# Counting tokens per expert with two products, and adding the second-layer biases to the residual early

## The edit

- The counts: VectorE adds up the choices of a partition's eight token tiles in three doubling sums (`by_two`, `by_four`, `chosen_sum`), and TensorE makes two products of 8 columns per sequence in place of nine of 72 to 8 columns. One more VectorE sum builds `place`.
- The biases: the products into `ps_z` come right after the gates are transposed. VectorE multiplies each half by `gb` and adds it to the residual `x1` (two operations on 128x512 per half). The first combining step reads only gathered rows, as a `tensor_scalar`. `gates_t` needs two buffers in place of five, and the ring of first-layer weights shrinks from 15 to 13.
- The start: the input's load is issued ahead of `wmod`'s, the statistics of sequence 0 come ahead of the modulation on VectorE, and ScalarE waits for the modulation only where it first uses it. TensorE's own wait for it stays ahead of its first transpose.
- The whole table of ticks is another one (its first lines, and what stands for `b2`, are shown).

```diff
-BEGIN = [0, 225, 446, 673, 892, 1123, 1346, 1576]
-BEGIN_EXPERTS = [0, 240, 484, 730, 981, 1217, 1444, 1688]
...
+BEGIN = [0, 245, 484, 727, 966, 1209, 1452, 1692]
+BEGIN_EXPERTS = [0, 285, 535, 798, 1061, 1328, 1605, 1873]
...
-      "gat_7": 1035, "b2_0": 941, "b2_1": 1067, "fin_0": 1171, "fin_1": 1189, "store_0": 1363,
...
+      "gat_7": 1092, "b2_0": 569, "b2_1": 689, "fin_0": 1171, "fin_1": 1228, "store_0": 1328, "store_1": 1376,
...
-EXPERTS = ("w", "xg", "xsT", "l1", "l2", "oev", "ost", "gat", "b2", "comb", "fin", "store")
...
+EXPERTS = ("w", "xg", "xsT", "l1", "l2", "oev", "ost", "gat", "comb", "fin", "store")
...
-        chosen = sb("chosen", [P, (J + 1) * E], F32R)
+
+
+        chosen, by_two, by_four = (sb(f"chosen_{n}", [P, (n + J) * E]) for n in (1, 2, 4))
+        chosen_sum = sb("chosen_sum", [P, (1 + J) * E], F32R)
...
-        gates_t = [sb(f"gates_t{i}", [J * E, P]) for i in range(LAG)]
+        gates_t = [sb(f"gates_t{i}", [J * E, P]) for i in range(2)]
+        bias = sb("bias", [P, JC, D])
...
-        W_RING, XG_RING, XS_RING, HID_RING, O_RING = 15, 3, 2, 2, 2
+        W_RING, XG_RING, XS_RING, HID_RING, O_RING = 13, 3, 2, 2, 2
...
+            stage(0, "load", 0)
             sp.dma_start(wmod_f, wmod).then_inc(s_w["mod"], 16)
-            stage(0, "load", 0)
...
-                    pos = of("prefix", b)[:, 0:(J + 1) * E]
-                    pe.matmul(pos, before[:, :], chosen[:, :], start=True, stop=False)
-                    for k in range(1, J + 1):
-                        last = pe.matmul(pos[:, k * E:], every[:, :], chosen[:, 0:(J + 1 - k) * E], start=False,
-                                         stop=(k == J))
+
+                    for k, sums in enumerate((before, every)):
+                        last = pe.matmul(of("prefix", b)[:, k * E:(k + 1) * E], sums[:, :], chosen_sum[:, J * E:], start=True,
+                                         stop=True)
...
-                    if 2 * b + n >= 1:
-                        pe.wait_ge(s_first, J * b + n * JC)
-                    pe.matmul(ps_z[:, :], gates_t[b % LAG][:, :], b2_f[:, n * CT:(n + 1) * CT], start=True, stop=True)\
+                    if b + n >= 1:
+                        pe.wait_ge(s_bias, CH * b + n)
+                    pe.matmul(ps_z[:, :], gates_t[i][:, :], b2_f[:, n * CT:(n + 1) * CT], start=True, stop=True)\
                         .then_inc(s_b2, 1)
...
+                    if b == 0 and n == 0:
+                        act.wait_ge(s_mod, 3)
...
-                    if b >= LAG:
-                        act.wait_ge(s_b2, CH * (b - LAG + 1))
-                    act.activation(gates_t[b % LAG][:, :], of("gT", b)[0:J * E, 0:P], ACT.Copy).then_inc(s_gt, 1)
+                    if b >= 2:
+                        act.wait_ge(s_b2, CH * (b - 1))
+                    act.activation(gates_t[i][:, :], of("gT", b)[0:J * E, 0:P], ACT.Copy).then_inc(s_gt, 1)
...
-            act.wait_ge(s_mod, 3)
...
-                step(b, 12, dve.tensor_tensor(chosen[:, 0:J * E], hot[:, 0, :], hot[:, 1, :], ALU.add))
+                step(b, 12, dve.tensor_tensor(chosen[:, E:], hot[:, 0, :], hot[:, 1, :], ALU.add))
+                step(b, 13, dve.tensor_tensor(by_two[:, 2 * E:], chosen[:, E:], chosen[:, 0:J * E], ALU.add))
+                step(b, 14, dve.tensor_tensor(by_four[:, 4 * E:], by_two[:, 2 * E:], by_two[:, 0:J * E], ALU.add))
+                step(b, CHOSEN, dve.tensor_tensor(chosen_sum[:, E:], by_four[:, 4 * E:], by_four[:, 0:J * E], ALU.add))
...
-                put(dve.scalar_tensor_tensor(place[:, :].rearrange("p (j e) -> p j e", e=E), by_tile(base[:, :]), float(P),
-                                                prefix[:, 0:J * E].rearrange("p (j e) -> p j e", e=E), ALU.mult, ALU.add))
+                put(dve.scalar_tensor_tensor(row[:, :], base[:, :], float(P), prefix[:, 0:E], ALU.mult, ALU.add))
                 soft_done(4)
                 soft(dve.tensor_reduce(z[:, :], power[:, 0:J * E].rearrange("p (j e) -> p j e", e=E), AX_X, ALU.add))
                 put_done(5)
-                put(dve.tensor_tensor(picked[:, :, :], hot[:, :, :], place[:, :].unsqueeze(1).to_broadcast([P, TOP, J * E]),
-                                         ALU.mult))
+                put(dve.tensor_tensor(place[:, :].rearrange("p (j e) -> p j e", e=E),
+                                      chosen_sum[:, 0:J * E].bitcast(F32).rearrange("p (j e) -> p j e", e=E), by_tile(row[:, :]),
+                                      ALU.add))
...
+                elif kind == "b2":
+
+                    dve.wait_ge(s_b2, CH * b + n + 1)
+                    if b + n >= 1:
+                        dve.wait_ge(s_x1b, CH * b + n)
+                    dve.tensor_tensor(bias[:, :, :], ps_z[:, :].rearrange("p (j d) -> p j d", d=D),
+                                      gb[:, b, :].unsqueeze(1).to_broadcast([P, JC, D]), ALU.mult).then_inc(s_bias, 1)
+                    dve.wait_ge(s_bias, CH * b + n + 1)
+                    dve.tensor_tensor(x1[b % LAG][:, half, :], x1[b % LAG][:, half, :], bias[:, :, :], ALU.add).then_inc(s_x1b, 1)
                 elif kind == "comb":
-                    c = n // JC
                     dve.wait_ge(s_gat[n], 16 * TOP * (b + 1))
-                    if n % JC == 0:
-                        dve.wait_ge(s_b2, CH * b + c + 1)
-                        if b >= 1:
-                            dve.wait_ge(s_y, CH * (b - 1) + c + 1)
+                    if n % JC == 0 and b >= 1:
+                        dve.wait_ge(s_y, CH * (b - 1) + n // JC + 1)
                     g = gate2[b % LAG]
-                    dve.scalar_tensor_tensor(u[:, n, :], og[:, 0, n, :], g[:, 0, n:n + 1],
-                                             ps_z[:, n % JC * D:(n % JC + 1) * D], ALU.mult, ALU.add).then_inc(s_first, 1)
+                    dve.tensor_scalar(u[:, n, :], og[:, 0, n, :], g[:, 0, n:n + 1], None, ALU.mult).then_inc(s_first, 1)
...
+                    dve.wait_ge(s_x1b, CH * b + n + 1)
...
+            for c in range(CH):
+                stage(0, "stat1", c)
...
-            schedule(stage)
+            schedule(lambda b, kind, n: None if (b, kind) == (0, "stat1") else stage(b, kind, n))
```

More of the change, by code:

```diff
@@ L35 @@
 FAR = -3e38
-BEGIN = [0, 225, 446, 673, 892, 1123, 1346, 1576]
-BEGIN_EXPERTS = [0, 240, 484, 730, 981, 1217, 1444, 1688]
-AT = {"load": -195, "zero": 135, "stat1_0": -125, "stat1_1": -101, "pow1": -73, "app1_0": -63, "app1_1": -57,
[19 rows of a table removed]
-EXPERTS = ("w", "xg", "xsT", "l1", "l2", "oev", "ost", "gat", "b2", "comb", "fin", "store")
+BEGIN = [0, 245, 484, 727, 966, 1209, 1452, 1692]
+BEGIN_EXPERTS = [0, 285, 535, 798, 1061, 1328, 1605, 1873]
+AT = {"load": -196, "zero": 245, "stat1_0": -141, "stat1_1": -115, "pow1": -114, "app1_0": -58, "app1_1": -16,
[19 rows of a table added]
+EXPERTS = ("w", "xg", "xsT", "l1", "l2", "oev", "ost", "gat", "comb", "fin", "store")
 BY_TICK = sorted((at + (BEGIN_EXPERTS if name.partition("_")[0] in EXPERTS else BEGIN)[b], b, k, name)
@@ L164, in adaln_moe_kernel @@
         gates = sb("gates", [P, J, E])
-        gates_t = [sb(f"gates_t{i}", [J * E, P]) for i in range(LAG)]
+        gates_t = [sb(f"gates_t{i}", [J * E, P]) for i in range(2)]
+        bias = sb("bias", [P, JC, D])
         gate2 = [sb(f"gate2_{i}", [P, TOP, J]) for i in range(LAG)]
         over = sb("over", [P, E, E])
-        n_tiles, base, ends = sb("n_tiles", [P, E]), sb("base", [P, E]), sb("ends", [P, E])
+        n_tiles, base, row, ends = (sb(n, [P, E]) for n in ("n_tiles", "base", "row", "ends"))
         place = sb("place", [P, J * E])
@@ L225, in adaln_moe_kernel @@
         s_gat = [sem(f"s_gat{j}") for j in range(J)]
-        s_b2, s_first, s_comb, s_fin = sem("s_b2"), sem("s_first"), sem("s_comb"), sem("s_fin")
+        s_b2, s_bias, s_x1b = sem("s_b2"), sem("s_bias"), sem("s_x1b")
+        s_first, s_comb, s_fin = sem("s_first"), sem("s_comb"), sem("s_fin")
         s_y = sem("s_y")
         s_store = [sem(f"s_store{c}") for c in range(CH)]
-        CHOSEN, SLOTTED, OWNED, SOFT = 12, 12, 15, 11
+        CHOSEN, SLOTTED, OWNED, SOFT = 15, 13, 16, 11
         ROUTE = CHOSEN + OWNED
@@ L731, in place_and_soften @@
                 prefix = of("prefix", b)
-                many = prefix[:, J * E:(J + 1) * E].unsqueeze(2).to_broadcast([P, E, E])
+                many = prefix[:, E:2 * E].unsqueeze(2).to_broadcast([P, E, E])
                 def put(ins):
@@ L772, in place_and_soften @@
                 put_done(6)
+                put(dve.tensor_tensor(picked[:, :, :], hot[:, :, :], place[:, :].unsqueeze(1).to_broadcast([P, TOP, J * E]),
+                                      ALU.mult))
+                put_done(7)
                 put(dve.tensor_reduce(pos[:, :], picked[:, :, :].rearrange("p k (j e) -> p (k j) e", e=E), AX_X, ALU.add))
@@ L775, in place_and_soften @@
                 soft(dve.tensor_scalar(total[:, :], total[:, :], 1.0, None, ALU.add))
-                put_done(7)
+                put_done(8)
```

(13 more changed lines are left out.)

## What the kernel has to compute

```python
h = _layernorm(x) * (1 + ca) + sa          # sa, ca, ga, sb, cb, gb = silu(c) @ wmod
x = x + ga * attn(h)                       # linear attention, heads of 16
h = _layernorm(x) * (1 + cb) + sb
logits = h @ Wg + bg
vals, idx = top_k(softmax(logits / 5), 2)
gates = scattered vals / (sum(vals) + 1e-9)
out_e = gelu(h @ W1[e] + b1[e]) @ W2[e] + b2[e]
x = x + gb * sum_e gates[e] * out_e
```

## Baseline

| | |
|---|---|
| median of 3 runs | 496.46 us (495.05 to 497.1) |
| profiled execution | 495.53 us, span 493.7 us, granted TensorE clock 0.913 of full |
| PE busy | 419.6 us (85%), 2824 matmuls |
| DVE busy | 311.7 us (63%) |
| ACT busy | 300.1 us (61%) |
| POOL busy | 301.4 us (61%) |
| chain that ended last | PE 42%, POOL 27%, issue 9%, DVE 9%, ACT 6%, DMA 4% |

### One profiled run, no edit

One profiled execution on the slowest core, in us unless ns is written; L12 is line 12 of the kernel. 1 busy time (PEld: TensorE's weight loads), 2 busy tenths in 40 slices (PEclk: granted clock), 3 DMA queues, 4 the chain that ended last, 5 costly groups with the idle time before them and its releaser, 6 DMA issues.

```text
span 493.7 us, 9831 instructions
## 1 busy us (share of the span) xinstructions
PE 419.6 (85%) x2824; PEld 351.4 (71%) x2824; DVE 311.7 (63%) x1094; ACT 300.1 (61%) x805; POOL 301.4 (61%) x293
## 2 busy tenths in 40 slices
PE   2578788699999999999999999989997999699410
PEld 2354475388889889887988798869887889499200
DVE  3387899585768577959787789866870712222423
ACT  1454553468689777758686878585737677376100
POOL 0320138527524887766787878877787777747571
PEclk9997968788999998899899999998998999889755
DMA  7900402384576663757275946664667689768412
GB/s 234 314 27 2 170 6 74 109 292 136 168 222 201 203 195 91 217 159 235 76 216 175 286 138 179 198 194 117 199 199 224 181 264 299 253 191 244 124 51 65
DMA packets 72263, 85.54 MB, mean 173 GB/s; under 512 B 9930, under 2 KB 53074, under 8 KB 71954
## 3 DMA queue, kind: packets, MB, share of 16 engines
q1 hardware_dynamic: 56674, 54.95, 37.1%
q0 software_dynamic: 8192, 16.79, 11.8%
q10 hardware_dynamic: 7344, 13.17, 7.3%
HBM read 53.40 MB, written 31.47 MB: 172 GB/s over the span
## 4 chain that ended last, share of the span: by engine, by line
PE 42%; POOL 27%; issue 9%; DVE 9%; ACT 6%; DMA 4%; POOLq 0%; ACTq 0%
POOL og L673 14%; POOL x_sort L663 10%; PE ps_o L488 8%; PE ps_hid L474 8%; PE bank L366 4%; ACT xn L516 4%; POOL rstd L639 3%; PE bank L400 3%; DVE stats L684 2%; DMA og<-o_sort,slots 2%; PE bank L435 2%; PE bank L379 2%; PE bank L394 2%; PE ps_x L462 2%; PE ps_z L495 2%
## 5 line engine op out<-in xcount | busy, mean ns | idle before, releaser
L663 POOL DMA_INDIRECT x_sort<-xn,slots x128 | 137.0, 1070 | 44.8 <-issue 35.7
L673 POOL DMA_INDIRECT og<-o_sort,slots x128 | 128.0, 1000 | 47.9 <-issue 38.2
L601 ACT ACTIVATE hid<-ps_hid,w 128x128 f32<-128x128 f32 x368 | 105.8, 374 | 40.3 <-PE ps_hid L474 35.3
L488 PE MATMUL ps_o<-w_f,hid 128*128 x736 | 102.8, 285 | 4.9 <-ACT o_s L609 3.4
L474 PEld LDWEIGHTS ps_hid<-xs_t,w 128*128 128x128 f32 x736 | 93.8, 196 | 12.7 <-issue 7.5
L474 PE MATMUL ps_hid<-xs_t,w 128*128 128x128 f32 x736 | 101.8, 282 | 0.8 <-ACT xs_t L591 0.8
L488 PEld LDWEIGHTS ps_o<-w_f,hid 128*128 128x128 f32 x736 | 93.1, 198 | 11.2 <-issue 10.9
L639 POOL TENSOR_TENSOR rstd<-var_eps,minus_half 128x8 f32<-128x8 f32 x16 | 29.1, 1817 | 86.1 <-DVE var_eps L694 85.9
L892 DVE SCALAR_TENSOR_TENSOR u<-og,gate,ps_z 128x128 f32<-128x128 f32 x64 | 21.7, 341 | 53.6 <-DMA og<-o_sort,slots 42.1
L366 PE MATMUL bank<-wqkvg_f,h 128*128 128x384 f32 x128 | 50.8, 519 | 4.3 <-ACT v L541 2.9
L836 DVE TENSOR_TENSOR qk_cos<-bank,rope_f 128x256 f32<-128x256 f32 x64 | 26.7, 417 | 32.0 <-PE bank L366 31.9
(11 more groups left out here) (127 smaller groups left out, 648.8 us busy)
## 6 DMA issues: line engine op xcount, KB each, us to landing
w<-in_w_all SPq DMA_DIRECT2D x184, 129.0 KB, 3.5
o_sort<-o_s ACTq DMA_DIRECT2D x48, 256.0 KB
xg<-x_sort SPq DMA_DIRECT2D x40, 256.0 KB, 4.2
x_sort<-zero SPq DMA_DIRECT2D x24, 256.0 KB, 4.1
xs<-in_x SPq DMA_DIRECT2D x8, 512.0 KB, 4.0
out<-y SPq DMA_DIRECT2D x16, 256.0 KB
x_sort<-xn,slots POOLq DMA_INDIRECT x128
og<-o_sort,slots POOLq DMA_INDIRECT x128
```

What stands on the lines that cost most here:

```text
L488: last = pe.matmul(ps_o[:, m % GROUP, :], hid[k % HID_RING][:, m % 2, h, :], second.rearrange("p e f -> p (e f)"), start=(h == 0), stop=(h ...
L601: last = act.activation(hid[k % HID_RING][:, m % 2, h, :], ps_hid[k % 2][:, m % 2, h, :], ACT.Gelu, bias=w[:, HID + h:HID + h + 1])
L663: pool.indirect_dma_start(x_sort[b % SORTS], bass.IndirectOffsetOnAxis(ap=at, axis=0), xn2[i][:, n, :], None).then_inc(s_scat[b % SORTS], 16)
L673: pool.indirect_dma_start(og[:, k, n, :], None, o_sort[i], bass.IndirectOffsetOnAxis(ap=at, axis=0)).then_inc(s_gat[n], 16)
```

## On the chip

The edit saved 2.8% of the run time.

The changed kernel took 482.33 us (479.37 to 487.56) beside 495.75 of before: a ratio of 0.9715, 95% interval 0.9645 to 0.9785. Measured once more, with six runs beside eleven new ones of before, it took 485.22 us beside 493.9, ratio 0.9827 (0.9788 to 0.9866). (One slow run at a lower clock is left out of the first ratio, 487.56 us, and one of the kernel with the counts put back, 492.21 us.)

The account below looks back on a forecast made before the run. TensorE's work and waits were taken to set the time between about 100 and 420 us. Gains of 9 (counts), 7 (biases) and 3 (start) less 2 (VectorE) made 17 us, so 479.5 us, range 468 to 490.

Parts of the forecast that it names:

- The sum behind it: Whole kernel: 9 us for counts, 7 for biases, 3 for start, less 2 for VectorE, 17 in all, so 479.5 us.
- 3 for the start: Kernel start: first statistics, moved ahead of the modulation, hide behind it, less a somewhat later `wmod`: 3 us gained.
- The step on the bound: Between about 100 and 420 us: TensorE, busy nine tenths of nearly every slice, sets the time by work and waits.
- The counts' term: Counting products on TensorE: 56 removed at 0.266 us, 14.9 us; 9 us counted, since GpSimd also works some eight tenths.
- The biases' term: Late sequences: bias products no longer wait for gathered rows (18.3 us of TensorE waits); following gathers start earlier: 7 us gained.
- The 2 us to be given back for VectorE's added work: VectorE: 22 us of added operations and some 6 us of small sums, mostly hidden; delays to TensorE cost 2 us.
- The way in which the kernel was to become slower: Attention evictions: VectorE's new work delays TensorE about 2.5 us per sequence, tail no earlier: 500 us; slower by over 0.5%: 0.07.

## Review

### Why the prediction was right, and where its steps were not

The forecast was 479.5 us with 468 to 490 as the range; 482.33 and 485.22 us were measured, so the time and the direction held. The sum behind it (9 us for the counts, 7 for the biases, 3 for the start, 2 back for VectorE) did not hold term by term.

That the total held is in part luck: 9 us stood for the counts, which gave nothing that could be measured, and nothing stood for the new order of stages, without which the early biases lose time.

The main cause of the gain: an earlier start, worth 4.1 us by itself, and a new order of stages with the biases added early in it. With the start undone, order, biases and counts together still made the kernel 5.3 us faster than before (ratio 0.9893, 0.984 to 0.9946). As the profiles read, both work by making GpSimd wait less, whose 256 indirect DMAs, mostly 0.97 us each with 0.30 us of issue between them, pace the end of the kernel. GpSimd's waits fell from 106.3 to 93.7 us in one profile of the changed kernel and to 102.8 in the other.

- The start. With this part alone in the old kernel the ratio was 0.9917 (0.989 to 0.9944), 4.1 us; with this part alone undone the new kernel took 488.68 us, where whole it took 482.33 or 485.22. It is the part shown best, from both sides, though against the second measurement the undoing is at the edge of the noise. The forecast said 3 us, by the right mechanism: the first transposes came at 13.33 us in place of 18.98.
- The new order of stages. Alone it gave 0.9971 (0.9938 to 1.0004), 1.4 us and at most 3. In its profile GpSimd's waits for statistics fell from 85.9 to 77.5 us, but with the biases still late its waits for expert results rose from 9.7 to 14.1 us. With start and counts changed too and only the biases late the kernel took 487.52 us, 7.3 us less than before; so start and order give much of the gain without early biases.
- The early biases. In the old order they made the kernel 24 us slower (518.5 us): as its trace reads, VectorE, in its fixed order, stood 26.9 us ahead of the bias stages. In the new order they cut GpSimd's waits for expert results from 14.4 to 7.8 us, and the last stretch, from sequence 7's first scatter to the last gather, from 97 to 91 us; taking them back cost 1 to 7 us. So they pay only in the new order; how they would do in the old one at other places than the one tried was not tested, and what the order is worth beside them is not known more finely.

The step on the bound held only in part. It was said that TensorE, busy nine tenths of each slice, sets the time up to 420 us, and GpSimd was read as eight tenths busy. TensorE does have two thirds of the chain of before between 100 and 300 us. But with the issue time of 0.30 us per DMA GpSimd's eight tenths are full, and from 300 us on the changed kernel's chain is 42.4% gathers, 22.5% scatters and 20.6% issue in one profile; in the other GpSimd has nearly all of it only from 380 us on. Leaving out half of TensorE's expert products in the last two sequences gave no gain (486.45 us). And behind TensorE's last expert product, at 460 us, GpSimd gathered the last sequence only, not the last two.

The counts' term was mis-sized and then lost. It was worked out as 56 products at 0.266 us, 14.9 us, of which 9 were to count. Products start 0.11 us apart, so nine take 1.00 us and two 0.22, and the change saves 6.2 us of TensorE. A row of before held the hint: 64 weight loads listed with 193 ns each would make 12.4 us, and the same row has them busy for 7.9, 0.12 us each, because they overlap. The Trainium skill warns of such sums in "Trainium Kernel Development and Optimization", Performance Expectations: "matmul busy time (the `TensorMatrix` row) is a bad metric for how close a kernel is to roofline, because matmuls are pipelined"; this trace agrees, 0.11 us from start to start beside 0.266 listed. And nothing of the 6.2 us reached the end: with the counts alone the kernel took 495.05 us beside 494.24, ratio 1.0007 (0.9976 to 1.0037), and TensorE waited instead, in one place 4.01 us for ScalarE, which waited for GpSimd's deviation behind a row of gathers. In the new kernel, putting the old counts back gave 486.71 us, a ratio of 0.9798 and so between the new kernel's own 0.9715 and 0.9827.

The biases' term, 7 us, had the wait right and the way to the end wrong. TensorE's 18.3 us of waiting did vanish, but in the tail the gathers of one sequence wait for the one buffer `og` and come in GpSimd's row anyway: from sequence 7's first scatter to the last gather it is 91 us after and 93 before. A part of TensorE's wait only changed its name, 5.8 us for an eviction that stands behind the combination of sequence 5. The 7 us are the upper end of what undoing the biases cost.

The 2 us to be given back for VectorE's added work were not measured by themselves; VectorE was 23.3 us busier.

The way in which the kernel was to become slower, the new order with VectorE's added work holding up the attention stages (500 us), did not come with the new order but with the old one: there the early biases cost 24 us. The new order is what avoids it, and the forecast counted it only as a risk.

### What to carry to other kernels

Before an engine is taken as having slack, add the issue time between its instructions to its busy time: 0.97 us busy and 0.30 us issue make a full engine look 76% busy. Price many small products by the distance between their starts, not by their listed durations. Where every engine follows one fixed order, a stage that waits less can still hold up what stands behind it, so a moved stage and its place in the order must be tried as one change. When waits of two kernels are compared by time, follow each wait by what it stands before: the 12 us ahead of the eighth deviation end at 151 us in one kernel and at 143 in the other, and are the same wait.

### What the runs showed of the hardware that was not expected

One program gave profiled spans of 478.3 and 486.1 us with the same 2768 products. TensorE was 403.8 us busy in one and 413.0 in the other, at a mean granted clock of 0.932 and 0.909. Most of the difference arises early: between 60 and 100 us the granted clock was 0.87 in the first and 0.71 in the second, and the first expert product came at 98.0 and 104.9 us. Columns: stretch; busy us (count) of PE, PEld, DVE, ACT, POOL; granted clock; DMA share; GB/s; first and second profile.

```profile
60.00:100.00 40.00, 31.51 (x157) 21.92 (x158) 35.10 (x137) 20.31 (x47) 21.40 (x21) 0.87 0.34 103
```

```profile
60.00:100.00 40.00, 33.39 (x126) 22.50 (x126) 32.35 (x117) 17.09 (x40) 21.52 (x20) 0.71 0.28 87
```

In these traces the granted clock has two levels, 2.4 and 1.2 GHz: in the kernel before, eight equal expert products at 114.26 us took 2.08 us in a stretch with a granted clock of 0.50, and the same eight took 1.06 us where it was 1.00. A value between them, as above, is a mixture over time. Ahead of 100 us TensorE still has gaps in both profiles, and how long the lower level lasted differs from run to run. The Trainium skill, "TensorE: Matmul & The Clock Gate", Part 1, calls the number of slow products at a kernel's start run-variable; these two profiles vary too, though most of it comes later, between 60 and 100 us, and 7 us lie between them at the first expert product. This may also be why the ratio came out at 0.9715 once and 0.9827 the second time, as far as two profiles can tell; that the clock is the cause and not a companion of the later start was not tried.
